# Output projections as three fp32r products of four head chunks, in the heads' bank

### What is the reference?

```python
# attention a: 16 heads of 64, ALiBi, causal; attention b: 8 heads of 128, rotary, causal
out = einsum('bhij,bhjd->bhid', softmax(sim), v)         # heads, 1024 values per token
return out @ w_out + b_out                               # attention a
r = einsum('bihd,hdm->bim', o, w_ao)                     # attention b

x = x + attn_a(layernorm(x)); x = x + ffn(layernorm(x))
x = x + attn_b(layernorm(x)); x = x + ffn(layernorm(x))  # ffn: top 2 of 8 experts
```

### Which lines change?

Heads and output weights are each split into a high part (a copy in fp32r) and a low part (what is left, in fp32r), and the projection is the sum of three products, high x high, high x low and low x high. ScalarE's copy of the heads is now the high part; VectorE makes the low part. `OT` keeps four chunks of both parts in place of eight of one, so there is a projection for every four units, and a residual for each of its halves. It is summed in bank 6, where the heads are, so the next `attend` waits for the residual. The weights are split once at the start of each attention stage. To make room for the low weights in attention a, two experts' `W1h` stay on chip and six are fetched; two of the six only once the scores are over. The last parts of the diff show where the pieces stand: in TensorE's queue and VectorE's of attention a, then those of attention b, and SyncE's of the experts.

```diff
-W1_ORDER = (4, 5, 6, 7, 0, 1, 2, 3)
-W1_STAY = 4
+W1_ORDER = (2, 3, 4, 5, 6, 7, 0, 1)
+W1_STAY = 2
...
+        def project(e, q, WOl, OT, ph, g, half):
+            o, c0 = bank[6], g % 2 * 4
+            e.wait_ge(q.v_ol, 4 * g + 4)
+            e.wait_ge(v_wlo, 16 * ph + 16)
+            if half:
+                e.wait_ge(q.v_x1, 2 * g + 1)
+            for t2 in range(2):
+                t = half * 2 + t2
+                for n in range(4):
+                    rows = slice(t * 128, (t + 1) * 128)
+                    H, L = OT[:, n, rows], OT[:, 4 + n, rows]
+                    wh, wl = WO[:, c0 + n], WOl[:, c0 + n]
+                    y = o[:, t2 * 256:t2 * 256 + 256]
+                    e.matmul(y, H, wh, start=n == 0, stop=False)
+                    e.matmul(y, H, wl, start=False, stop=False)
+                    i = e.matmul(y, L, wh, start=False, stop=n == 3)
+            i.then_inc(q.m_y, 1)
+        def head_high(e, q, OT, u):
+            e.wait_ge(q.m_o, u + 1)
+            if u > 3:
+                e.wait_ge(q.m_y, 2 * (u // 4))
+            e.copy(OT[:, u % 4], bank[6][:]).then_inc(q.a_o, 1)
+        def head_low(e, q, OT, u):
+            e.wait_ge(q.a_o, u + 1)
+            e.tensor_tensor(OT[:, 4 + u % 4], bank[6][:], OT[:, u % 4].bitcast(F32), ALU.subtract).then_inc(q.v_ol, 1)
...
                         if u:
-                            e.wait_ge(q.a_o, u)
+                            e.wait_ge(q.v_ol, u)
+                        if u > 3 and u % 4 == 0:
+                            e.wait_ge(q.v_x1, u // 2)
...
-                        for t2 in range(2):
-                            t = half * 2 + t2
-                            for ch in range(8):
-                                i = e.matmul(bank[7][:, t2 * 256:t2 * 256 + 256], OT[:, ch, t * 128:(t + 1) * 128],
-                                             WO[:, ch], start=ch == 0, stop=ch == 7)
-                        i.then_inc(q.m_y, 1)
...
                                 scores(h + 2, 2)
+                                if u > 3 and u % 4 == 0 and hl:
+                                    outproj(u // 4 - 1, 1)
                                 turn_p(h, 1)
...
-                            if p == 0 and bt:
-                                outproj(bt - 1, hl)
+                            if u > 3 and u % 4 == 0 and hl == 0:
+                                outproj(u // 4 - 1, 0)
...
                                     if t == 3:
                                         invert(h + 1)
+                                        if u and hl == 0:
+                                            head_low(e, q, OT, u - 1)
+                                    if u > 3 and u % 4 == 0 and hl and t == 2:
+                                        residual(u // 4 - 1, 1)
...
+                            if u > 3 and u % 4 == 0 and hl == 0:
+                                residual(u // 4 - 1, 0)
...
                             turn_p(u, 1)
+                            if u > 3 and u % 4 == 0:
+                                outproj(u // 4 - 1, 0)
                             scores(u + 1, 1)
...
-                        if p == 0 and bt:
-                            outproj(bt - 1, 0)
+                        if u > 3 and u % 4 == 0:
+                            outproj(u // 4 - 1, 1)
...
-                        if p == 0 and bt:
-                            outproj(bt - 1, 1)
...
                                 maxima(u + 1, t)
+                                if u and t == 3:
+                                    head_low(e, q, OT, u - 1)
                                 between(u, 3 - t)
+                                if u > 3 and u % 4 == 0 and t == 2:
+                                    residual(u // 4 - 1, 0)
...
-                        e.dma_start(flat(W1h[:, W1_STAY:E]), w1hD[:, W1_STAY:E]).then_inc(d_w, 16)
+                        e.dma_start(flat(W1h[:, W1_STAY:6]), w1hD[:, W1_STAY:6]).then_inc(d_w, 16)
...
                     scores_over(e)
+                    if not last:
+                        e.dma_start(flat(W1h[:, 6:E]), w1hD[:, 6:E]).then_inc(d_w, 16)
```

More of the change, by code:

```diff
@@ L432, in places, with wo_high, wo_low @@
                 e.scalar_tensor_tensor(place[:, off:off + n], v, -1.0, pl[:, 1, 0:n], ALU.add, ALU.add).then_inc(r_ls, 1)
+        def wo_high(e, WOr, ph, n):
+            cs = slice(2 * n, 2 * n + 2)
+            e.wait_ge(d_wo, 16 * ph + 16)
+            e.copy(WO[:, cs], WOr[:, cs]).then_inc(a_whi, 1)
+        def wo_low(e, WOr, WOl, ph, n):
+            cs = slice(2 * n, 2 * n + 2)
+            e.wait_ge(a_whi, 16 * ph + 12 + n + 1)
+            e.tensor_tensor(WOl[:, cs], WOr[:, cs], WO[:, cs].bitcast(F32), ALU.subtract).then_inc(v_wlo, 1)
+        def project(e, q, WOl, OT, ph, g, half):
[23 more added lines that the diff above has]
+            e.tensor_tensor(OT[:, 4 + u % 4], bank[6][:], OT[:, u % 4].bitcast(F32), ALU.subtract).then_inc(q.v_ol, 1)
         def attention_a():
@@ L442, in attention_a @@
             q = Phase("", 3)
-            v_q, v_v, v_kd, p_xb, v_kz = (sem(n) for n in ("v_q", "v_v", "v_kd", "p_xb", "v_kz"))
-            v_z, v_gw, v_w1 = sem("v_z"), sem("v_gw"), sem("v_w1")
+            v_q, v_v, v_kd, p_xb = (sem(n) for n in ("v_q", "v_v", "v_kd", "p_xb"))
+            v_gw, v_w1 = sem("v_gw"), sem("v_w1")
             d_tab, p_qs = sem("d_tab"), sem("p_qs")
@@ L453, in attention_a @@
                 xTl = b("xTl", [128, 2, 2, 512], F32R)
+                KL = b("q2", [128, 2, 2, 512], F32R)
                 QS, KS = (b(f"q{i}", [128, 2, 2, 512], F32R) for i in range(2))
-                KL = b("q2", [128, 2, 2, 512], F32R)
+                with ExitStack() as early:
+                    WOr = sb("WOr_0", [128, 8, D], F32, early)
+                WOl = b("WOl", [128, 8, D], F32R)
                 V = b("V", [128, 2, TT, 512])
@@ L458, in attention_a @@
                 PT = b("PT", [128, 2, WIDE])
-                OT = b("OT", [128, 8, 512])
+                with ExitStack() as early:
+                    ST = sb("ST", [128, 8, 512], F32, early)
+                OT = b("OT", [128, 8, 512], F32R)
                 tab = b("tab", [128, 512])
@@ L618, in attend, with outproj @@
                         i.then_inc(q.m_o, 1)
[L620 to L634, removed]
-                        for t2 in range(2):
-                            t = half * 2 + t2
-                            for ch in range(8):
-                                i = e.matmul(bank[7][:, t2 * 256:t2 * 256 + 256], OT[:, ch, t * 128:(t + 1) * 128],
-                                             WO[:, ch], start=ch == 0, stop=ch == 7)
-                        i.then_inc(q.m_y, 1)
+                    def outproj(g, half):
+                        project(e, q, WOl, OT, 0, g, half)
                     def gate_turn(bt, kc):
@@ L644, in gate_turn @@
                         if kc == 0:
-                            e.wait_ge(q.v_x1, 2 * bt + 2)
+                            if bt == NB - 1:
+                                e.wait_ge(r_st, 1)
                             e.wait_ge(q.v_xT, turned(min(bt + 2, NB - 1), 1))
@@ L772, in heads @@
                     def heads(u):
-                        e.wait_ge(q.m_o, u + 1)
                         if u == 0:
                             e.wait_ge(v_wlo, 12)
-                        if u > 7:
-                            e.wait_ge(q.m_y, 2 * (u // 8))
-                        e.copy(OT[:, u % 8], bank[6][:]).then_inc(q.a_o, 1)
+                        head_high(e, q, OT, u)
                     def gate_in(bt):
@@ L836, in scalar @@
                                     split(n)
+                            if u in (1, 2):
+                                wo_high(e, WOr, 0, 2 * u + hl - 2)
                             if p == 1 and nx:
@@ L925, in invert, with residual @@
                         e.reciprocal(rc[:, h % 3], rs[:, h % 3]).then_inc(q.v_rc, 1)
-                    def residual(bt, half):
-                        k = bt % 3
-                        e.wait_ge(q.m_y, 2 * bt + half + 1)
+                    def residual(g, half):
+                        bt = g // 2
+                        e.wait_ge(q.m_y, 2 * g + half + 1)
                         e.wait_ge(p_xb, 4 * bt + 4)
-                        xh = X[:, k, 2 * half:2 * half + 2]
-                        e.tensor_tensor(xh, bank[7][:].rearrange("p (t d) -> p t d", t=2), xh,
+                        xh = X[:, bt % 3, 2 * half:2 * half + 2]
+                        e.tensor_tensor(xh, bank[6][:].rearrange("p (t d) -> p t d", t=2), xh,
                                         ALU.add).then_inc(q.v_x1, 1)
@@ L987, in between @@
                                 normal(0, bt + 1, at - 10)
[L989 to L993, removed]
+                    e.memset(mhalf[:], -0.5).then_inc(v_set, 1)
+                    e.memset(idT[:], 0.0).then_inc(v_set, 1)
+                    e.memset(KL[64:128, :, 0].bitcast(F32), 0.0).then_inc(v_set, 1)
```

(60 more changed lines are left out.)

55 lines of the change are left out of this document (27 added, 28 removed).

### Where does the old version spend its time?

How to read it: one execution, slowest core, us unless ns; L and a number is a source line. 1 busy time by engine, 2 the same in 40 slices (tenths; PEclk the granted TensorE clock), 3 DMA queues, 4 the chain that set the end, 5 groups by cost and what they waited for, 6 DMA issues and landing times.

```text
span 2411.0 us, 38394 instructions
## 1 busy us (share of the span) xinstructions
PE 2158.9 (90%) x11652; PEld 1732.9 (72%) x11652; DVE 1504.0 (62%) x4317; ACT 1452.8 (60%) x3769; POOL 1284.3 (53%) x1450
## 2 busy tenths in 40 slices
PE   6798989898989899898996899999999999889993
PEld 5576767676767777677885787777777778667782
DVE  5666666666656666556764667566665665646665
ACT  4776767676767676533442767667676565624443
POOL 3664454555545455466653555555656555446661
PEclk7999999999999999999998999999999999899996
DMA  3230000000000000323341001010010000422426
GB/s 121 90 112 27 1 27 1 16 12 10 18 10 19 10 10 20 155 86 84 110 130 55 18 19 44 10 36 27 18 45 10 18 19 1 187 62 81 156 88 234
DMA packets 55141, 132.34 MB, mean 55 GB/s; under 512 B 12257, under 2 KB 30209, under 8 KB 53921
## 3 DMA queue, kind: packets, MB, share of 16 engines
q1 hardware_dynamic: 37216, 92.58, 10.6%
q0 software_dynamic: 17728, 37.32, 5.4%
HBM read 81.51 MB, written 48.35 MB: 54 GB/s over the span
## 4 chain that ended last, share of the span: by engine, by line
PE 58%; ACT 13%; DVE 10%; POOL 8%; issue 7%; DMA 3%; SPq 0%; another core or an unknown queue 0%; ACTq 0%; POOLq 0%; DVEq 0%
PE bank L616 5%; PE bank L638 5%; PE bank L2073 4%; PE bank L600 4%; ACT P L759 3%; PE bank L1394 3%; PE bank L1374 3%; PE bank L585 2%; ACT P L1506 2%; PE bank L2047 2%; PE bank L586 2%; PE bank L2048 2%; PE bank L1359 2%; PE bank L2049 2%; ACT q L750 2%
## 5 line engine op out<-in xcount | busy, mean ns | idle before, releaser
L1096 POOL TENSOR_TENSOR P<-P,rc 128x128 f32<-128x128 f32 (+3 forms) x512 | 355.4, 725 | 396.4 <-DVE rc L925 395.8
L917 DVE CUSTOM_DVE_ANT_0 P<-bank,tab 128x512 f32<-128x512 f32 (+3 forms) x512 | 241.4, 485 | 126.3 <-PE bank L586 120.3
L759 ACT ACTIVATE P<-P,mn 128x128 f32<-128x128 f32 (+3 forms) x512 | 281.5, 552 | 44.4 <-DVE mn L917 40.8
L770 ACT COPY PT<-bank 128x512 f32<-128x512 f32 (+1 forms) x384 | 193.8, 516 | 128.9 <-PE bank L600 120.6
L1853 POOL TENSOR_TENSOR rf<-rp 128x512 f32<-128x512 f32 x128 | 163.5, 1278 | 171.2 <-DVE rp L1684 169.1
L1860 POOL TENSOR_TENSOR q<-rf,q 128x512 fp32r<-128x512 f32 x128 | 162.3, 1289 | 172.1 <-ACT q L1489 169.1
L600 PE MATMUL bank<-cst,P 128*128 128x128 f32 x1280 | 209.7, 279 | 36.4 <-ACT PT L770 18.7
L585 PE MATMUL bank<-q 128*128 128x512 f32 (+3 forms) x512 | 186.4, 375 | 51.3 <-DVE mn L917 32.0
L2277 POOL DMA_INDIRECT yD<-Yf,place x142 | 139.0, 979 | 132.8 <-ACT Yf L2137 121.2
L600 PEld LDWEIGHTS bank<-cst,P 128*128 128x128 f32 x1280 | 152.8, 142 | 68.7 <-POOL P L1096 25.6
L2123 ACT ACTIVATE sgf<-glf 128x256 f32<-128x256 f32 x142 | 59.3, 418 | 203.8 <-DVE glf L2194 203.8
(11 more groups left out here) (230 smaller groups left out, 6056.4 us busy)
## 6 DMA issues: line engine op xcount, KB each, us to landing
hD<-hh SPq DMA_DIRECT2D x16, 512.0 KB, 2.6
W1lf<-w1lD SPq DMA_DIRECT2D x2, 4096.0 KB, 12.7
yg<-yD SPq DMA_DIRECT2D x14, 512.0 KB, 4.4
X<-in_x SPq DMA_DIRECT2D x8, 512.0 KB, 4.6
stage<-in_w SPq DMA_DIRECT2D x8, 512.0 KB, 3.6
w1hD<-W1A SPq DMA_DIRECT2D x8, 512.0 KB, 2.6
w1lD<-stage SPq DMA_DIRECT2D x8, 512.0 KB, 3.6
rD<-xn SPq DMA_DIRECT2D x8, 512.0 KB, 2.9
```

Of the source, the lines that this page charges most:

```text
L759: i = e.activation(ps, ps, ACT.Exp, bias=mn[:, pb, t:t + 1], scale=-1.0, accum_out=rs[:, pb, t:t + 1])
L770: e.copy(PT[:, h % 2, PTO[cs[0]]:PTO[cs[0]] + w], bank[4 + n % 2][:, 0:w]).then_inc(q.a_pt, 1)
L917: e.tensor_tensor_reduce(out=P[:, pb, OFF[t]:OFF[t] + w], in0=score(h, t), in1=tab[:, 512 - w:512], scale=-SLOPES[h % 16], scalar=3e38, op ...
L1096: i = e.tensor_tensor(ps, ps, rc[:, h % 3, t:t + 1].broadcast_to([128, w]), ALU.mult)
```

### How long did it take before?

| | before |
|---|---|
| time, median of 3 runs | 2413.74 us (2410.32 to 2417.59) |
| the profiled execution's own time | 2412.79 us |
| its span | 2411.0 us |
| PE busy | 2158.9 us (90%) |
| PE weight loads busy | 1732.9 us (72%) |
| DVE busy | 1504.0 us (62%) |
| ACT busy | 1452.8 us (60%) |
| POOL busy | 1284.3 us (53%) |
| share of the chain that ended last | PE 58%, ACT 13%, DVE 10%, POOL 8%, issue 7% |

### Faster or slower?

Change in run time: +1.7%.

The changed kernel takes 2450.71 us (median of 9 runs, 2444.92 to 2457.79) against 2408.39 us for the kernel before in the runs beside it; the ratio is 1.0174, with a 95% interval of 1.0155 to 1.0192. The forecast was 2380 us.

A forecast was written before the change was run, and what follows sets the result against it. TensorE was taken to bound the two attention stages. From 2413.7 us, minus 40 for products, plus 8 for VectorE's work, plus 3 for expert weights, minus 3 for shorter pieces gave about 2382, rounded to 2380 us, range 2352 to 2406.

The forecast's parts named there:

- VectorE's new work: On VectorE: 128 subtractions, 89 us, and 32 more residual additions, 22 us; 8 us of it put on the path.
- nothing net for the rest: 3 us added for expert weights now coming after the scores, 3 us taken back for shorter projection pieces.
- most of this falls into its waits: VectorE, first attention stage: about 65% to 70% busy; added work mostly fills its 120.3 us of waiting for scores.
- The term for the products: TensorE, both attention stages: projection halves go from 221 us to about 180 us with fp32r products, 40 us less.
- The other side: VectorE's queue and heads' bank make TensorE wait; 74 us of 111 on the path, about 2448 us; slower: chance 0.09.

### Why was the prediction wrong?

The prediction was 2380 us: 40 us less for the products, 8 us more for VectorE's new work, and nothing net for the rest. The measured time is 2451 us against 2408 us, 1.7% slower. The main cause is the subtraction that makes the low part of the heads: without it the changed kernel took 2401 us (ratio 0.9969, 0.9950 to 0.9988), so it costs about 49 us, where the prediction put it at less than 8. Some 7 of the 49 may be another thing: a stop of TensorE in the second attention stage that lasts 11.4 us in the changed kernel and 4.7 us without the subtraction, and whose cause is open.

**The step that failed: "most of this falls into its waits".** VectorE waits 120 us in all for scores, both before and after, and the prediction took that sum for slack that the 86 us of subtractions and the residual additions would fill. The slack was elsewhere. The subtraction stands between two maxima of an in-order queue; in the unit behind a projection VectorE has no slack there, and the maximum that TensorE needs comes 0.7 us later, of which 0.58 us is the subtraction's own time. TensorE waits for the subtraction itself, by its semaphore, only 5.3 us in all. Three runs separate place from length. Cut to 8 of 512 columns, the subtraction's busy time fell from 86.2 to 19.0 us, and the kernel took 2433 us, only 17 us less. Taken out, 2401 us. Kept at full length but moved behind the last maximum in one unit of four, 2416 us, which is 35 us less than the changed kernel for the same work. (The kernel before took 2408 to 2412 us beside these runs, so differences are good to about 4 us.)

The traces say where that lies. From its first head copy to its last, the first attention stage took 942.5 us before and 971.4 after the change, 943.3 with the subtraction moved and 939.4 without it. The second took 784.9 and 809.5 us, then 802.1 and 789.3 us. So moving the subtraction takes back the whole loss of the first stage, and 7 of the 25 us that the second lost. Taking it out gives back another 13 us there, about 6 of them by a shorter stop of TensorE.

**Two mechanisms of the loss were not in the prediction.** The first: GpSimd holds VectorE up, and this is why the short subtraction cost nearly as much in the first stage as the long one. A VectorE instruction on 4 values a partition took 0.15 us before and 0.80 us with the 8-column subtraction ahead of it, since it then met a GpSimd instruction in flight; of the two comparisons behind it, which took 0.78 and 0.18 us before, the second now took 1.03 us. So a delay of 0.07 us became 0.6 us. In the changed kernel itself this part is small: the first comparison took 0.99 us in place of 0.78. The Trainium skill, "SBUF — State Buffer", section "Who interferes with whom", says that a VectorE instruction with two SBUF inputs and a GpSimd instruction that reads SBUF take one shared pair of ports, as an exclusive lock, and the one that issued later blocks fully. This case's trace agrees: in the kernel with 8 columns the comparison that started at 512.69 us ended at 513.72, within 0.05 us of the end of GpSimd's run of four instructions (510.87 + 2.80).

The second: TensorE's clock. In the unit right behind the projection in the middle of a batch (the sixth head copy of eight, in the first stage) TensorE waited 1.60 us for the late maximum, where it waited 1.16 us before; the granted clock then fell from 2.4 to 1.2 GHz in seven of seven such units, for 3.4 to 10.2 us each time, against two of seven before the change, and again two of seven with the subtraction moved (a wait of 1.47 us) or taken out (1.16 us). The wait alone does not decide it: with fp32 products the same 1.60 us was followed by a fall in six of seven units with the full subtraction, and in five of seven with 8 columns. What else decides is not shown. Over the whole kernel the time at 1.2 GHz rose from 169 to 240 us, worth about 35 us. The Trainium skill, "TensorE: Matmul & The Clock Gate", section "Terms", says that the penalty is about the throttled time times (1 - K/N), half of it here. The trace agrees: 38 us less work and 35 us of clock make 3 us less busy time of TensorE, and 2.6 us were measured (2158.9 to 2156.3). The rest of the loss, 38 us, is idle time. In the first stage, from 60 to 920 us, the low clock is the larger part of the loss: its time went from 28 us (2 x (0.02 x 540 + 0.01 x 320)) to 86 us (2 x 0.05 x 860), worth 29 us, while TensorE's idle time there rose by 13 us, from 73.6 to 86.7 us.

**The term for the products was right in size on the engine and too large in time.** A half of four chunks takes 2.85 us where 2.8 was forecast, and the 64 halves save 38 us of TensorE's work. In time, fp32r against fp32 was worth 28 us without the subtraction (2429 to 2401), 15 us with 8 columns and 16 to 20 us with all of it. Part of what is missing is clock: without the subtraction, the time at 1.2 GHz is 2 x 0.039 x 2395.5 = 187 us with fp32r and 2 x 0.034 x 2426.9 = 165 us with fp32, which is 11 us of time, and nearly all of the difference between 28 and 40.

**Another part of the shorter projection was never on the path.** In the second attention stage the two units around the start of a batch held 14 us of projection before and took 36.4 us. After, they hold 5.9 us, and they take 34.0 us. Without the subtraction they take 33.7 us with fp32r products and 33.7 us with fp32 products, which are 1 us more of projection. What bounds them is, as far as the timeline of the changed kernel shows, GpSimd:

```profile
1861.41 0.96 POOL L295 DMA_INDIRECT slotD<-cst,dI  x1 [0.30 <-issue]
...
1862.64 2.54 POOL L1909 TENSOR_TENSOR q<-rf,q 128x512 fp32r<-128x512 f32 x2 [0.27 <-ACT q L1530]
...
1865.46 1.04 POOL L1860 TENSOR_TENSOR rstd<-ve,mhalf 128x4 f32<-128x4 f32 x1
1866.54 0.73 DVE L1708 TENSOR_SCALAR xn<-X,mv,rstd 128x256 f32<-128x256 f32 x2 [4.68 <-POOL rstd L1860]
```

GpSimd issues four indirect stores and two rotary products before the deviation that VectorE's next step needs, and VectorE stands still for 4.68 us (7.87 us at this place before). The long projection used to fill that time. The change took 8 us of work from under this wait, and put half of the projection into the middle of the batch, into a unit that went from 13.5 to 17.3 us. That the two units take the same with 1 us more and 1 us less of projection was measured; that GpSimd's order is what holds them is read from the trace, and was not tried.

**The grouping was put at nothing net, and costs 19 us.** With fp32 products and no subtraction, four chunks at a time in the heads' bank took 2429 us (ratio 1.0083, 1.0057 to 1.0108). The part above is one source. A stop of TensorE of 8.3 us in the first stage is another: the kernel before has none, and every kernel that projects four chunks at a time has one (6.5 to 10.0 us); its cause is open. How the rest splits between the bank, twice the residual additions and the split of the weights stays open too. The coupling through the bank does show in the changed kernel, but small: `attend` waits 8.3 us in all for a residual.

**The other side was named, with the right place and the wrong measure.** The prediction's way to a slower kernel, at a chance of 0.09, was that the low part sits between two maxima of an in-order queue and two thirds of VectorE's 111 us land on the path, 2448 us in all. The place was right. That the time was nearly right is luck: cutting 67 of the 86 us of subtractions gave only 17 us back, and moving one subtraction in four gave back 35, so the cost does not go by the share of the work.

### What carries over to other kernels?

Idle time of an in-order engine is slack only where it lies: before putting an instruction between two that another engine waits for, look at the unit in which that engine waits already, and put the new one behind the last of them. When VectorE and GpSimd both run on SBUF, check whether the small instructions behind the insertion now meet GpSimd's long ones. And when TensorE's work falls while its mean clock falls too, count the clock drops, and look at the waits ahead of them; here they cost 35 us, and the faster products had taken 38 us of work away.

### What did the runs show that I had not expected?

A short instruction can cost more than a long one in another place: with the 8-column subtraction (19.0 us busy) the kernel took 2433 us, and with the full one moved in one unit of four (86.5 us busy) 2416 us.

There are also stretches in which TensorE, VectorE and ScalarE all stand still; the changed kernel has one of 6.50 us of TensorE in the first stage, while GpSimd goes on, and one of 11.40 us in the second, in which GpSimd stops too, for 10.04 us. In the timeline:

```profile
314.32 0.70 PE L588 MATMUL bank<-xTh,Wl 128*128 128x512 f32 x1 [6.50 <-issue]
...
1571.81 0.79 PE L1368 MATMUL bank<-WhB,xTh 128*128 128x512 f32 x1 [11.40 <-ACT V L1536]
```

The first is there in all kernels that project four chunks at a time (6.5 to 10.0 us) and not in the kernel before; the second measures 11.4 and 10.4 us with the full subtraction, 4.0 and 4.7 us without it or with its short form, and is not there with fp32 products. For the first the profile names no engine that ends it ("issue"); the second it puts down to a ScalarE copy, but ScalarE had stood still itself. Their cause was not tested, and stays open.
